# A graph-attention score formed on VectorE with one exponential per tile, in a new order of all engines

### What is the reference?

```python
h = jnp.einsum('bnf,fo->bno', x, w)
e_src = jnp.einsum('bno,o->bn', h, a_src)
e_dst = jnp.einsum('bno,o->bn', h, a_dst)
e = jax.nn.leaky_relu(e_src[:, :, None] + e_dst[:, None, :], negative_slope=0.2)
e = jnp.where((a > 0)[None, :, :], e, -jnp.inf)
alpha = jax.nn.softmax(e, axis=-1)
out = jnp.einsum('bij,bjo->bio', alpha, h)
```

### Which lines change?

VectorE forms leaky_relu before the mask. A constant per row does not alter a softmax, so slope times the source's score is left out: with s' = 0.8 times the source score and d the target score, the tile is max(d + s', 0.2 d). `a_src` is therefore scaled by 0.8 when weights are prepared, and ScalarE writes a second row, 0.2 d. `score` then subtracts the tile from the mask, with a minimum per row, and one exponential with scale -1 gives the tile and its row sum. The two exponentials, the maximum, the GpSimd step `pair_coefficients` and the buffers for them are gone; a buffer `prod` is added that nothing uses. In the lists of all engines the iteration starts at another point: the end of one batch's attention (from `turn_p` 2 on for TensorE) and the layer 3 steps of the batch before it now stand in the next iteration. The order within the iteration and the drain changes too, and so does the order in which the two `side` banks are filled; the last fills of the drain have a list of their own.

```diff
+                nc.scalar.activation(d2_row[:, h * HALF:(h + 1) * HALF], side_bank[k][:, :], ACT.Copy, scale=SLOPE)
                 nc.scalar.activation(d_row[:, h * HALF:(h + 1) * HALF], side_bank[k][:, :],
                                      ACT.Copy).then_inc(side_free[k], 1)
...
-            def exponentials(b, i):
-                n = T * b + i
-                wait(act, coef_step, COEF_STEPS * b + PAIR_STEPS * (i // 2 + 1))
-                wait(act, p_max, n - 1)
-                nc.scalar.activation(e2[:, i % 2, :], tm[:, i % 4, :], ACT.Exp,
-                                     bias=b2[:, i:i + 1], scale=SLOPE).then_inc(e2_done, 1)
-                act.wait_ge(e2_done, n + 1)
-                nc.scalar.activation(tm[:, i % 4, :], tm[:, i % 4, :], ACT.Exp,
-                                     bias=b1[:, i:i + 1]).then_inc(exps, 1)
+            def exponential(b, i):
+                wait(act, scored, T * b + i + 1)
+                if i == 0:
+                    wait(act, rinv_done, b)
+                nc.scalar.activation(tm[:, i % 4, :], tm[:, i % 4, :], ACT.Exp, bias=dm[:, i:i + 1], scale=-1.0,
+                                     accum_out=rsum[:, i:i + 1]).then_inc(exps, 1)
...
+            def leaky(b, i):
+                if i == 0:
+                    wait(dve, *drained("D0", b))
+                    wait(dve, *drained("D1", b))
+                    wait(dve, s_ready, b + 1)
                 wait(dve, p_tr, T * b + i - 3)
...
+                nc.vector.scalar_tensor_tensor(out=tm[:, i % 4, :], in0=d_row[:, :], scalar=s_col[:, i:i + 1],
+                                               in1=d2_row[:, :], op0=ALU.add, op1=ALU.max).then_inc(leaky_done, 1)
+            def score(b, i):
+                wait(dve, leaky_done, T * b + i + 1)
+                wait(dve, exps, T * (b - 1) + i + 1)
                 nc.vector.memset(wait_cell[:, i % 4:i % 4 + 1], 0.0)
-                nc.vector.tensor_tensor_reduce(tm[:, i % 4, :], mask[:, i, :], d_row[:, :], 1.0, -3.4e38,
-                                               ALU.add, ALU.max, dm[:, i:i + 1]).then_inc(scored, 1)
-            def maximum(b, i):
-                if i == 0:
-                    wait(dve, rinv_done, b)
-                wait(dve, exps, T * b + i + 1)
-                nc.vector.scalar_tensor_tensor(out=tm[:, i % 4, :], in0=tm[:, i % 4, :], scalar=1.0,
-                                               in1=e2[:, i % 2, :], op0=ALU.mult, op1=ALU.max,
-                                               accum_out=rsum[:, i:i + 1]).then_inc(p_max, 1)
+                nc.vector.tensor_tensor_reduce(tm[:, i % 4, :], mask[:, i, :], tm[:, i % 4, :], -1.0, 3.4e38,
+                                               ALU.add, ALU.min, dm[:, i:i + 1]).then_inc(scored, 1)
...
             def turn_p(b, i):
                 n = T * b + i
-                wait(pe, p_max, n + 1)
+                wait(pe, exps, n + 1)
```

More of the change, by code:

```diff
@@ L71, in side_fills @@
 def side_fills():
-    banks = {step: bank for step, _, bank in SIDE_STEPS}
-    order = FILL_STEPS + [(step, t + offset) for t in range(LAST) for step, offset, _ in SIDE_STEPS
-                          if 0 <= t + offset < B]
+    order = FILL_STEPS + [(step, t + offset) for t in range(B - 1) for step, offset in SIDE_STEPS
+                          if 0 <= t + offset < B] + DRAIN_STEPS
     fills, counts = {}, [0, 0]
     for step, b in order:
-        fills[step, b] = banks[step], counts[banks[step]]
-        counts[banks[step]] += 1
+        if (step, b) not in fills:
+            fills[step, b] = SIDE_BANK[step], counts[SIDE_BANK[step]]
+            counts[SIDE_BANK[step]] += 1
     return fills
 SIDE_FILLS = side_fills()
-SIDE_OFFSET = {step: offset for step, offset, _ in SIDE_STEPS}
-FILLS_PER_ITERATION = [sum(bank == k for _, _, bank in SIDE_STEPS) for k in range(2)]
+SIDE_OFFSET = {step: offset for step, offset in SIDE_STEPS}
+FILLS_PER_ITERATION = [sum(SIDE_BANK[step] == k for step, _ in SIDE_STEPS) for k in range(2)]
 def side(step, b):
@@ L493, in pair_coefficients @@
             @for_batches
[L494 to L514, removed]
             def u2_low(b):
@@ L755, in fill @@
                 stage_h1(0, 0)
[L756 to L762, removed]
-            def iteration(t):
+            def iteration(t):
+                stage_h1(t, 1)
+                pt_high(t - 1, 3)
+                spread_d(t, 0)
+                apply_norm(t - 2, 2)
+                exponential(t - 1, 6)
+                spread_d(t, 1)
+                stage_h1(t, 2)
+                pt_high(t - 1, 4)
+                pt_high(t - 1, 5)
+                exponential(t - 1, 7)
+                read_moments(t - 2)
+                evacuate_av(t - 1, 0)
+                apply_norm(t + 1, 1)
+                evacuate_hi(t - 2, "L2p", 0, ot_hi, o2_hi)
+                spread_hw(t - 2)
+                exponential(t, 0)
+                evacuate_hi(t - 2, "L2p", 1, ot_hi, o2_hi)
+                pt_high(t - 1, 6)
@@ L765, in iteration @@
                 pt_high(t - 1, 7)
                 apply_norm(t + 2, 0)
+                exponential(t, 1)
                 evacuate_hi(t + 1, "hT", 0, u_hi, t_hi)
+                pt_high(t, 0)
+                exponential(t, 2)
                 evacuate_hi(t + 1, "hT", 1, u_hi, t_hi)
-                pt_high(t, 0)
-                exponentials(t, 2)
-                exponentials(t, 3)
+                exponential(t, 3)
+                pt_high(t, 1)
                 evacuate_av(t - 1, 1)
-                pt_high(t, 1)
+                exponential(t, 4)
@@ L774, in iteration @@
                 evacuate_hi(t + 2, "L0p", 0, ot_hi, o0_hi)
                 split_h1(t)
-                exponentials(t, 4)
+                exponential(t, 5)
                 evacuate_hi(t + 2, "L0p", 1, ot_hi, o0_hi)
-                exponentials(t, 5)
                 stage_h1(t + 1, 0)
                 pt_high(t, 2)
[L781 to L785, removed]
@@ L799, in iteration @@
-                exponentials(t + 1, 1)
-            def drain():
+            def drain():
+                stage_h1(B - 1, 1)
+                pt_high(B - 2, 3)
+                spread_d(B - 1, 0)
+                apply_norm(B - 3, 2)
+                exponential(B - 2, 6)
+                spread_d(B - 1, 1)
+                stage_h1(B - 1, 2)
+                pt_high(B - 2, 4)
+                pt_high(B - 2, 5)
+                exponential(B - 2, 7)
+                evacuate_av(B - 2, 0)
+                read_moments(B - 3)
+                evacuate_hi(B - 3, "L2p", 0, ot_hi, o2_hi)
+                spread_hw(B - 3)
+                exponential(B - 1, 0)
+                evacuate_hi(B - 3, "L2p", 1, ot_hi, o2_hi)
+                pt_high(B - 2, 6)
@@ L803, in drain @@
                 pt_high(B - 2, 7)
+                exponential(B - 1, 1)
                 pt_high(B - 1, 0)
-                exponentials(B - 1, 2)
+                exponential(B - 1, 2)
+                exponential(B - 1, 3)
                 pt_high(B - 1, 1)
+                pt_high(B - 1, 2)
                 split_h1(B - 1)
                 evacuate_av(B - 2, 1)
[L809 to L812, removed]
+                exponential(B - 1, 4)
@@ L813, in drain @@
                 pt_high(B - 1, 3)
                 apply_norm(B - 2, 2)
-                exponentials(B - 1, 6)
+                exponential(B - 1, 5)
                 pt_high(B - 1, 4)
-                evacuate_av(B - 1, 0)
+                exponential(B - 1, 6)
                 read_moments(B - 2)
                 pt_high(B - 1, 5)
-                exponentials(B - 1, 7)
+                exponential(B - 1, 7)
                 spread_hw(B - 2)
@@ L830, in drain @@
                 evacuate_h3(0, 1)
-                for i in range(0, 4):
-                    copy_v(0, i)
+                copy_v(0, 0)
+                copy_v(0, 1)
+                copy_v(0, 2)
+                copy_v(0, 3)
                 apply_norm3(2)
-                for i in range(4, 6):
-                    copy_v(0, i)
+                copy_v(0, 4)
+                copy_v(0, 5)
                 evacuate_h3(1, 0)
-                for i in range(6, 8):
-                    copy_v(0, i)
+                copy_v(0, 6)
@@ L839, in drain @@
+                copy_v(0, 7)
                 evacuate_h3(1, 1)
-                for i in range(0, 2):
-                    copy_v(1, i)
+                copy_v(1, 0)
+                copy_v(1, 1)
                 apply_norm(B - 1, 2)
-                for i in range(2, 6):
-                    copy_v(1, i)
+                copy_v(1, 2)
+                copy_v(1, 3)
+                copy_v(1, 4)
                 evacuate_h3(2, 0)
-                for i in range(6, 8):
-                    copy_v(1, i)
+                copy_v(1, 5)
@@ L858, in drain @@
+                spread_hw(B - 1)
+                copy_v(2, 4)
+                copy_v(2, 5)
+                copy_v(2, 6)
+                copy_v(2, 7)
                 evacuate_h3(3, 0)
```

(184 more changed lines are left out.)

220 lines of the change are left out of this document (88 added, 132 removed).

### What does the profiler show before the change?

How to read it: one execution, slowest core, us unless ns; L and a number is a source line. 1 busy time by engine, 2 the same in 40 slices (tenths; PEclk the granted TensorE clock), 3 DMA queues, 4 the chain that set the end, 5 groups by cost and what they waited for, 6 DMA issues and landing times.

```text
span 889.8 us, 13444 instructions
## 1 busy us (share of the span) xinstructions
PE 806.0 (91%) x4513; PEld 699.9 (79%) x4513; DVE 563.4 (63%) x1499; ACT 446.2 (50%) x778; POOL 297.4 (33%) x610
## 2 busy tenths in 40 slices
PE   5596597999999999999978779899999999999998
PEld 4485497978988888889777768688888888888886
DVE  5433669899998988998997987862232453222211
ACT  6423679577776865766676656751121453011100
POOL 2451346565646465655253246410010210000000
PEclk9995698999999989989999979999999999999999
DMA  7010020101100110010010121003000010000011
GB/s 262 1 48 24 1 72 1 49 1 48 49 29 20 47 47 21 27 48 24 1 48 1 69 92 52 1 1 119 1 1 0 25 37 24 13 0 1 1 48 47
DMA packets 24022, 31.10 MB, mean 35 GB/s; under 512 B 1312, under 2 KB 18720, under 8 KB 23968
## 3 DMA queue, kind: packets, MB, share of 16 engines
q1 hardware_dynamic: 23968, 30.41, 9.9%
HBM read 17.83 MB, written 12.58 MB: 34 GB/s over the span
## 4 chain that ended last, share of the span: by engine, by line
PE 63%; DVE 14%; issue 11%; POOL 5%; ACT 4%; DMA 1%; SPq 1%; DVEq 0%; ACTq 0%; POOLq 0%
PE tr L1580 29%; PE side L1406 5%; PE side L1399 5%; PE side L1408 5%; PE tr L1370 3%; DVE junk L1076 3%; ACT hn L627 3%; PE pv_bank L1492 3%; DVE tm L1016 2%; PE side L1421 2%; PE side L1423 2%; PE side L1422 2%; DVE pt_lo L1025 2%; DVE st L948 2%; DVE xb L1104 1%
## 5 line engine op out<-in xcount | busy, mean ns | idle before, releaser
L1580 PE MATMUL tr<-uu_hi,at_lo 128*128 128x512 f32 x384 | 149.8, 390 | 0.0
L1580 PE MATMUL tr<-uu_lo,at_hi 128*128 128x512 f32 x384 | 149.5, 389 | 0.0
L1580 PE MATMUL tr<-uu_hi,at_hi 128*128 128x512 f32 x384 | 149.4, 389 | 0.0
L741 ACT ACTIVATE uu_hi<-v 128x512 fp32r<-128x512 f32 x32 | 20.2, 631 | 154.5 <-DVE v L1165 154.5
L1007 DVE CUSTOM_DVE_ANT_0 tm<-mask,d_row 128x1024 f32<-128x1024 bf16 x64 | 89.1, 1395 | 1.3 <-issue 1.3
L1165 DVE TENSOR_TENSOR v<-tr,v 128x512 f32<-128x512 f32 x32 | 22.1, 691 | 104.2 <-PE tr L1580 104.2
L1016 DVE SCALAR_TENSOR_TENSOR tm<-tm,e 128x1024 f32<-128x1024 f32 x64 | 80.0, 1259 | 7.9 <-ACT tm L677 7.7
L1580 PEld LDWEIGHTS tr<-uu_lo,at_hi 128*128 128x128 f32 x384 | 72.1, 188 | 15.0
L1580 PEld LDWEIGHTS tr<-uu_hi,at_lo 128*128 128x128 f32 x384 | 72.1, 188 | 14.9
L1580 PEld LDWEIGHTS tr<-uu_hi,at_hi 128*128 128x128 f32 x384 | 72.1, 188 | 14.8
L1370 PE MATMUL tr<-ident,tm 128*128 128x128 f32 x512 | 73.2, 290 | 9.1 <-DVE tm L1016 5.1
(11 more groups left out here) (181 smaller groups left out, 2043.4 us busy)
## 6 DMA issues: line engine op xcount, KB each, us to landing
a_nat<-in_adj SPq DMA_DIRECT2D x8, 512.0 KB, 8.4
x_scratch<-xa SPq DMA_DIRECT2D x8, 512.0 KB, 4.7
xb<-x_scratch SPq DMA_DIRECT2D x8, 512.0 KB, 3.3
x_scratch<-xb SPq DMA_DIRECT2D x8, 512.0 KB, 2.6
xg<-x_scratch SPq DMA_DIRECT2D x8, 512.0 KB, 5.8
out<-xg SPq DMA_DIRECT2D x16, 256.0 KB, 2.3
xc<-in_x SPq DMA_DIRECT2D x7, 512.0 KB, 3.9
tm<-in_x SPq DMA_DIRECT2D x1, 512.0 KB, 9.9
```

Of the source, the lines that this page charges most:

```text
L1580: last = nc.tensor.matmul(ring[n % 4][:, :], w[:, j, i * P:(i + 1) * P], m[:, j, :], start=(j == 0 and w is at_lo), stop=(j == T - 1 and m ...
```

### How long did it take before?

| | before |
|---|---|
| median of 3 runs | 891.39 us (888.76 to 896.84) |
| span of the profiled execution | 889.8 us |
| TensorE matmul busy | 806.0 us, 91% |
| VectorE busy | 563.4 us, 63% |
| ScalarE busy | 446.2 us, 50% |
| GpSimd busy | 297.4 us, 33% |

### Did it help?

New time over old: 0.9654, so faster.

The changed kernel took 861.31 us (median of 4 runs, 859.74 to 863.34), against 894.12 us (888.76 to 898.43) of the kernel before beside it. The ratio is 0.9654, with a 95% interval of 0.9616 to 0.9693. The profiled execution has a span of 860.4 us, against 889.8 us.

A forecast was written before the change was run, and what follows sets the result against it. The prediction took TensorE to bound the kernel where most attention batches run, VectorE close behind, and took back TensorE idle time at start, middle and drain: 891.4 - 4 - 8 - 7 = 872 us, 8 in 10 between 854 and 891 us.

The forecast's parts named there:

- the place: Between 100 and 450 us, TensorE bounds the kernel at 326.45 us of 350, and VectorE follows closely at 314.43 us.
- priced alike: On VectorE, the lost maximum (64 times 1.26 us) and the gained add-and-max cost the same; masking stays at 1.4 us.
- the sum: Over the whole kernel, TensorE idle time taken back: 891.4 - 4 - 8 - 7 = 872 us.
- the start: Before the middle periods, a tile's shorter way to TensorE takes back 4 us of its idle time.
- in the middle about 1.3 us in each of six periods: From 100 to 450 us, TensorE idle time taken back, 8 us in all; VectorE at 90% leaves no more slack.
- the drain: At the pipeline's end, 7 us of TensorE's idle time is taken back.
- alone gives nothing: From 100 to 450 us, ScalarE loses 73 us of exponentials but has over 100 us free, so no gain.
- The rival: L2 turns moved a batch later wait for full VectorE: 2 us per period, some in drain, 905 us; slower had 0.12.

### Why was the prediction right in direction and range, and short in size?

**What caused the outcome.** The change made the kernel faster, 861.3 against 894.1 us, because the new form of the score and the new lists together leave TensorE, which bounds the kernel, fewer waits. In the profiled executions TensorE is idle for 63.3 us instead of 83.8, and its products, which are the same, take 797.1 us instead of 806.0. Neither part of the change brought this by itself in the placements that were tried. The new form in the old lists, with the add-and-max right ahead of the masking pass, took 926.4 us; the old form in the new lists, with the maximum at places of my choice, 954.1 us. Together they cut the period of the pipeline, from one batch to the next, in the middle from 61.3 to 56.6 us: TensorE is idle in it for 0.9 instead of 2.7 us, and its 381 products take 55.7 instead of 58.6 us, as its granted clock is 1.00 instead of 0.94. Two separate pieces were measured inside the gain. Putting a second exponential back on ScalarE cost 10.8 us; putting VectorE's adding of the node scores back ahead of one evacuation cost some 10 us. Whether the two add up was not tried, and the rest of the 30 us is spread over places that were not tried one by one.

**Right: the place.** TensorE bounds the middle, VectorE stands close behind it, and layer 4 is untouched: 290.25 and 290.27 us. VectorE's passes were priced alike, and they are (1.29 and 1.37 us against 1.26 and 1.40 us).

**Short: the sum took idle time alone.** The forecast took back 19 us of TensorE's idle time: 4 at the start, 8 in the middle, 7 in the drain. Its idle time fell by 20.5 us, 6.1, 8.7 and 5.7 in these parts. What the sum left out is busy time, which fell by 8.9 us over the kernel. That the idle time came out so near is luck in part, since at the start the way that was priced does not bring it by itself.

**Half right: the start.** 4 us were forecast, for the first tile's shorter way to TensorE. That way did become 4.6 us shorter (4.2 instead of 8.8 us). The next propagation started 8.6 us earlier: the source scores were ready 2.7 us earlier in the new order, and from their copy to the propagation it took 11.8 instead of 17.8 us. But the shorter way does not bring this alone. With the new form in the old lists the tile's way was at most 4.9 us, and the propagation still came 18.4 us after the copy. TensorE waited 10.1 us there for VectorE's evacuation of the transposed h, which stood behind two passes of 3.00 and 3.24 us. In the kernel before it waited 5.1 us for this evacuation, behind one masking pass of 2.98 us; in the changed kernel it waits 0.55 us, for GpSimd's low part of g. The old form in the new lists needed 19.0 us from the copy. Where the lists fit, the tile's way counts: a second exponential made the 11.8 us 13.2 us.

**Wrong: "in the middle about 1.3 us in each of six periods".** It was 3.6 us on average in each of five, 18.2 us in all: 8.7 us of idle time, near the 8 that were forecast, and 9.5 us of busy time. The step that failed is that only TensorE's idle time was held to be recoverable and its busy time fixed, since its work is the same. The row of the stretch had shown it: the granted clock was 0.96 over it, and the products of a stretch at a lower clock can be had back. That the clock and not the form makes this part is shown by the kernel before itself: from batch 3 to 4 it ran at a clock of 1.00 and its products took 55.3 us, as in the changed kernel (55.3 to 55.7); from batch 5 to 6 they took 58.6 us at 0.94. The old form with one evacuation moved also had 1.00 in four periods, with 55.4 to 55.6 us. Its total stayed at 891.1 us all the same: in its profile the middle gained 5.4 us, the drain lost 4.8 us and loading 2.1 us. Each clock here is that of one execution, so how much of the 9.5 us comes back in every execution is not shown.

**Wrong in size: the drain.** 7 us were forecast from 450 us on; between the propagation of batch 7 and layer 4 only 2.6 us came. The idle time fell by 5.7 us, but the products took 3.1 us longer, at a granted clock of 0.93 instead of 0.96. It is the step of the middle again, with the other sign.

**Wrong: ScalarE's relief "alone gives nothing".** ScalarE was idle for over 100 us of the 350, and yet a second exponential per tile costs the changed kernel some 10 us. In a list that is followed in order, idle time in sum is no slack: the 1.15 us also stand ahead of the evacuations that follow in ScalarE's list, and in a middle period the chain that ended last ran through the added exponential and the evacuation behind it to TensorE, which was idle for 2.1 instead of 0.9 us.

**The rival had the wrong reason.** The way to 905 us was that steps of the third layer, moved a whole batch later, wait for a full VectorE. They were not moved. In TensorE's lists before and after, layer 3 of a batch stands at the same place between the steps of the next batch's attention, after its second product and ahead of tile 6; only the iteration is cut at another point. But the form can make the kernel slower: in the old lists it loses 34 us. The loss is a wait chain that no price of a single pass shows. VectorE's two passes for a tile, 1.28 and 1.22 us, took 3.16 and 3.09 us beside two GpSimd operations that read SBUF; the evacuation that TensorE needs stood behind them, and TensorE waited 3.8 us in a middle period. The kernel before had one such pass there, of 3.0 to 3.15 us, and TensorE waited 0.2 to 1.8 us in the middle. With that evacuation moved ahead of the two passes, and nothing else, the time fell from 926.4 to 898.7 us and the wait vanished, though the passes were still slow. The Trainium skill, "SBUF — State Buffer", section "SBUF: two separate sides", describes this: the two engines share a port pair, and the one that comes second stands still for the whole operation of the other. The traces agree, with 3.16 and 3.09 us. In the changed kernel the collision is still there, a masking pass of 2.77 us, but the evacuation of the half that frees the bank stands ahead of it. TensorE waits 0.9 us there, for GpSimd's low part of g, which takes 3.23 instead of 2.42 us beside VectorE's add-and-max.

**Open:** why the clock falls in some stretches and not in others. In the kernel before, the period from batch 3 to 4 had waits of 1.5, 1.1 and 1.0 us and a clock of 1.00; the one from batch 5 to 6 had 1.6, 0.9 and 0.2 us and 0.94. The changed kernel with the node scores first had waits of 0.7 and 1.7 us and a clock of 1.00 in one period, one of 1.6 us and 0.97 in the next. Neither the length of a single wait nor their sum decides it. Open too is whether other places for the maximum in the new lists, or for the add-and-max in the old ones, would have brought more of the gain.

### What carries over to other kernels?

When a form of computation changes in a kernel whose engines follow fixed lists, the lists have to be made again for it: look for each evacuation that frees a buffer of the bounding engine, and see what stands ahead of it in its own engine's list, at the time that it really takes there. Read the granted clock beside the busy time of the bounding engine, for busy time at a lower clock is time that can be had back. And cut both traces at the same instruction of the bounding engine, part by part, before any cause is named; a shorter middle can be lost again in the drain.

### What did the runs show of the hardware?

VectorE's pass with two SBUF inputs and GpSimd's pass over a 128x1024 tile hold each other up, both ways. VectorE's 1.22 us become 2.77 us when GpSimd came first. When VectorE came first, GpSimd's 2.42 us become 3.23 us; both are in one period of the changed kernel (start, duration), first GpSimd, then VectorE:

```profile
308.62 3.23 POOL L474 TENSOR_TENSOR g_lo<-hn,g_hi 128x1024 fp32r<-128x1024 f32 x1 [5.05 <-DVE g_hi L961]
```

```profile
308.36 1.28 DVE L997 SCALAR_TENSOR_TENSOR tm<-d_row,s_col 128x1024 f32<-128x1024 f32 x1
309.56 0.69 DVE L969 TENSOR_TENSOR u<-side,u 128x512 fp32r<-128x512 f32 x1
310.17 2.77 DVE L1006 CUSTOM_DVE_ANT_0 tm<-mask,tm 128x1024 f32<-128x1024 bf16 x1
```

The evacuation between them, which reads one input from PSUM, took its usual 0.69 us beside the same GpSimd operation.
